# Two attention layers on one core: two pairs of heads per double cycle, scores side by side, and the second layer reading its input where it lies

## The chip, the core and the metric

One NeuronCore of a Trainium2 chip runs the whole kernel. The metric is the device time of one execution in microseconds (us).

## What is computed

32 graphs of 256 nodes with 256 features pass two layers. Each layer is masked self-attention with a residual and a LayerNorm; the first also normalises its input. In both, head size is 64.

```python
# layer 0: 8 heads; gamma, beta, bias
h = layernorm(x) * gamma + beta
q, k, v = split(h @ w_qkv.T)                  # 8 heads of 64
scores = where(adj | eye, q @ k.T * 64**-0.5, -1e9)
x = layernorm(x + softmax(scores) @ v @ w_out.T + b_out)
# layer 1: 4 heads, no norm of the input
q, k, v = x @ Wq, x @ Wk, x @ Wv              # 4 heads of 64
sim = where(adj, q @ k.T * 64**-0.5, -max)
x = layernorm(x + softmax(sim) @ v @ Wo + bo)
```

## The kernel before

**Numbers as two halves.** Each f32 operand of a product is split into two f16 parts, high and low, and a product is three matmuls (high by high, high by low, low by high). ScalarE (ACT) writes the high part (a copy to f16), VectorE (DVE) or GpSimd (POOL) the low part (the difference).

**The work of one graph** is 2 tiles of nodes by 2 of features, and a *pair of heads* is the unit: 4 pairs in layer 0, 2 in layer 1. For a pair, `scores` on TensorE (PE) makes 12 matmuls of 64 rows by 256 columns, one head in each half of the array (L1129); `mask_pair` on DVE adds the mask and takes the minimum (4 custom instructions, L989); `exponentials` on ACT (4, L798) write `prob`. The even head's probabilities are transposed on PE (`transpose_even`, 4 f32 transposes, L1144), then split by `even_high` (ACT, L777) and `even_low` (DVE, L967). The odd head's are split first (`odd_high`, ACT, L786; `odd_low`, DVE L975 or POOL L650 by the table `POOL_ODD`) and transposed by a DMA that SyncE (SP) issues (`oddT`, L499). `values` on PE (24 matmuls of 65 columns, L1168 to L1171) makes the sums, `invert_sums` and `normalise_pair` on DVE (L1001, L1013) the attention rows.

**Chunks.** Between pairs, PE does projection work in *chunks* of 12 matmuls of 256 columns or 6 of 512 (L1055): QK (queries and keys of one pair, of the next graph), V (values), OUT (the output product of an older graph; in layer 0 two slots, the first called `OUT_BEGIN`). Chunks alternate between two PSUM banks, and `work` waits until the chunk before the last is read (`work_read`, which `low_part` or `residual` on DVE raises after `high_part` on ACT has run). The tables `LAYER0.plan` and `LAYER1.plan` give the slot of each: layer 0 has 8 slots per graph, V, OUT_BEGIN, OUT, QK0, QK1, QK2, QK3, V; layer 1 has 4, QK0, QK1, V, OUT. Two slots go with each pair.

**Order.** Nothing is scheduled by a planner. Every engine has a function `iteration(it)`, one call per graph, which writes its instructions in order by hand; a semaphore wait stands in front of what depends on another engine. `pairs_back(it, p, lag)` names the pair `lag` pairs before pair p. On PE a pair's turn is `scores(p)`, `transpose_even(p-1)`, `values(p-2)`, two chunks. `over_graphs` unrolls the first and last iterations of each layer and loops over the rest, two graphs per turn. A graph's input is prepared two iterations ahead, its output product two behind, its last norm two or three behind.

**Data.** `mid` in SBUF holds all 32 graphs between the layers, and its last 12 graph places stage the weights at the start. A layer-1 graph is read from `mid` by two SP copies of 256 KB, to `x_in` (`load_input`) and `x_res` (`load_residual`). Layer 1's weights and the biases are loaded at the very start (L565 to L571) and split in iterations 1 and 2.

## Time and profile before

| | |
|---|---|
| device time, median of 3 runs | 972.55 us (971.17 to 972.58) |
| the profiled execution: its time, its span | 971.31 us, 969.6 us |
| PE busy, matmuls | 917.7 us, 95% (11904) |
| PE weight loads busy | 718.3 us, 74% |
| DVE busy | 865.6 us, 89% |
| ACT busy | 840.0 us, 87% |
| POOL busy | 721.7 us, 74% |
| granted PE clock, mean | 0.989 of 2.4 GHz |
| DMA, mean | 151.22 MB, 156 GB/s |

A matmul's busy time in the profile is longer than the step from its start to the next one's, since matmuls are pipelined; so PE is read here by the steps between starts. An instruction of DVE or ACT, too, starts a little before the one ahead of it has ended.

### The profile page before, as it was taken

The numbers are of one execution on the slowest core, as the hardware profiler recorded it, in microseconds if no ns is written. First come the engines' busy times: TensorE is split into PE (matmuls) and PEld (weight loads), VectorE is DVE, ScalarE is ACT, GpSimd is POOL, SyncE is SP. The second block draws the span as 40 slices with busy tenths as digits, with TensorE's granted clock in tenths as the row PEclk, the third lists the DMA queues.
The fourth block names the chain that finished last, engine by engine and source line by source line (L and its number), as shares of the span: only waits on it lengthen the run. The fifth ranks groups of instructions, "written<-read, shape, count | busy, mean of one in ns | idle before, by whom it ended". The sixth has DMA issues, their size and how long they took to land. (4 is left out here: it accounts for less than half of the span.)

```text
span 969.6 us, 36863 instructions
## 1 busy us (share of the span) xinstructions
PE 917.7 (95%) x11904; PEld 718.3 (74%) x11904; DVE 865.6 (89%) x2952; ACT 840.0 (87%) x1801; POOL 721.7 (74%) x875
## 2 busy tenths in 40 slices
PE   1899999999999999999999999999999999999983
PEld 1667777777777777777777777778788888888772
DVE  3789999999999999999999999888899999999983
ACT  3788998899889989988998898888899999999883
POOL 5567777777777777777777776587787878788763
PEclk9999999999999999999999999999999999999996
DMA  7357776666666666666666677789888888888884
GB/s 200 70 120 147 140 145 138 146 137 142 142 140 144 136 150 133 143 140 147 136 143 143 140 153 138 150 161 196 184 190 208 192 201 200 197 200 194 185 169 100
DMA packets 434231, 151.22 MB, mean 156 GB/s; under 512 B 392449, under 2 KB 421633, under 8 KB 434177
## 3 DMA queue, kind: packets, MB, share of 16 engines
q1 hardware_dynamic: 434176, 150.53, 72.1%
q8 instruction: 30, 0.49, 0.2%
q14 instruction: 25, 0.20, 0.1%
HBM read 24.64 MB, written 8.39 MB: 34 GB/s over the span
## 5 line engine op out<-in xcount | busy, mean ns | idle before, releaser
L989 DVE CUSTOM_DVE_ANT_0 score_ps<-score_ps,mask 128x256 f32<-128x256 f32 x768 | 302.9, 457 | 49.1 <-PE score_ps L1129 42.2
L798 ACT ACTIVATE prob<-score_ps,low_max 128x256 f32<-128x256 f32 x768 | 306.5, 475 | 4.3 <-DVE low_max L989 4.0
L1055 PE MATMUL work_ps<-hT,w_hi 128*128 128x256 f16 x1536 | 262.1, 275 | 22.5 <-DMA hT<-h_split 20.4
L1055 PE MATMUL work_ps<-hT,w_lo 128*128 128x256 f16 x768 | 210.8, 274 | 0.0
L1055 PEld LDWEIGHTS work_ps<-hT,w_hi 128*128 128x128 f16 x1536 | 141.5, 98 | 43.5 <-issue 21.7
L777 ACT ACTIVATE probT_hi<-probT_ps 128x512 f16<-128x512 f32 x192 | 114.6, 597 | 63.8 <-PE probT_ps L1144 59.0
L650 POOL TENSOR_TENSOR prob_split<-prob,prob_split 128x512 f16<-128x512 f32 x96 | 111.5, 1162 | 60.2 <-ACT prob_split L786 60.2
L1055 PE MATMUL work_ps<-wo_hi,attnT 128*128 128x256 f16 x768 | 142.6, 274 | 10.0 <-DMA attnT<-attn_split 6.6
L909 DVE SCALAR_TENSOR_TENSOR qk_lo<-work_ps,qk_hi 128x512 f16<-128x512 f32 x192 | 131.6, 686 | 14.1 <-ACT qk_hi L733 13.1
L733 ACT ACTIVATE qk_hi<-work_ps 128x512 f16<-128x512 f32 x192 | 116.2, 605 | 26.7 <-PE work_ps L1055 26.7
L634 POOL TENSOR_TENSOR attn_split<-attn,attn_split 128x512 f16<-128x512 f32 x96 | 113.6, 1184 | 29.6 <-ACT attn_split L768 29.4
L1055 PE MATMUL work_ps<-w_hi,hT 128*128 128x512 f16 (+1 forms) x512 | 133.8, 326 | 0.0
L1144 PE MATMUL probT_ps<-ident,prob 128*128 128x128 f32 x768 | 125.8, 286 | 4.5 <-DVE probT_lo L967 3.7
L967 DVE TENSOR_TENSOR probT_lo<-probT_ps,probT_hi 128x512 f16<-128x512 f32 x192 | 126.8, 660 | 0.4 <-ACT probT_hi L777 0.4
L661 POOL TENSOR_SCALAR mask<-adj_in 128x512 f32<-128x512 uint8 x64 | 124.3, 1941 | 0.0
L786 ACT ACTIVATE prob_split<-prob 128x512 f16<-128x512 f32 x192 | 122.8, 640 | 1.1
L1144 PEld LDWEIGHTS probT_ps<-ident,prob 128*128 128x128 f32 x768 | 80.5, 140 | 44.9 <-issue 41.5
L989 DVE DVE_READ_ACCUMULATOR2_ANT low_max<- 128x1 f32 x768 | 108.8, 142 | 0.0
L1129 PE MATMUL score_ps<-qk_hi 64*128 64x256 f16 x768 | 106.6, 274 | 0.0
L1055 PE MATMUL work_ps<-wo_lo,attnT 128*128 128x256 f16 x384 | 105.3, 274 | 0.0
L1129 PE MATMUL score_ps<-qk_lo,qk_hi 64*128 64x256 f16 x768 | 104.6, 269 | 0.0
L1129 PE MATMUL score_ps<-qk_hi,qk_lo 64*128 64x256 f16 x768 | 104.6, 269 | 0.0
(65 smaller groups left out, 2480.3 us busy)
## 6 DMA issues: line engine op xcount, KB each, us to landing
x_in<-in_x SPq DMA_DIRECT2D x32, 256.0 KB, 2.9
x_res<-in_x SPq DMA_DIRECT2D x32, 256.0 KB, 2.8
mid<-y_out SPq DMA_DIRECT2D x32, 256.0 KB, 2.5
x_in<-mid SPq DMA_DIRECT2D x32, 256.0 KB, 2.5
x_res<-mid SPq DMA_DIRECT2D x32, 256.0 KB, 2.5
out<-y_out SPq DMA_DIRECT2D x32, 256.0 KB, 2.5
adj_in<-in_adj SPq DMA_DIRECT2D x64, 64.0 KB, 2.1
oddT<-prob_split SPq DMA_TRANSPOSE x192, 3.3
```

The costliest lines, as they stand in the source:

```text
L634: nc.gpsimd.tensor_tensor(attn_split[b][:, :, 1, :], attn[b][:, :, :], attn_split[b][:, :, 0, :], ALU.subtract).then_inc(attn_lo_done, 1)
L661: nc.gpsimd.tensor_scalar(mask[g.par][:, :, :], adj_in[g.par][:, :, :], BIG, BIG, ALU.mult, ALU.subtract).then_inc(mask_raw if g.layer is ...
L733: e = nc.scalar.activation(qk_hi[:, qk_place(g, c.index), :], ps[:, :], ACT.Copy, scale=1 / WSCALE)
L777: nc.scalar.activation(probT_hi[p % 2][:, :, :], in_two(probT_ps), ACT.Copy).then_inc(probT_hi_done, 1)
L786: nc.scalar.activation(prob_split[p % 2][:, 0], prob[p % 2][1][:, :, :], ACT.Copy).then_inc(odd_hi_done, 1)
L798: e = nc.scalar.activation(prob[p % 2][b][:, qt, :], score_ps[p % 2][b][:, qt * NODES:(qt + 1) * NODES], ACT.Exp, bias=low_max[:, p % 2, b ...
L909: e = nc.vector.scalar_tensor_tensor(out=qk_lo[:, qk_place(g, c.index), :], in0=ps[:, :], scalar=1 / WSCALE, in1=qk_hi[:, qk_place(g, c.in ...
L967: nc.vector.tensor_tensor(probT_lo[p % 2][:, :, :], in_two(probT_ps), probT_hi[p % 2][:, :, :], ALU.subtract).then_inc(probT_lo_done, 1)
L989: e = nc.vector.tensor_tensor_reduce(sc, sc, mask[g.par][:, qt, :], -SCALE, BIG, ALU.add, ALU.min, low_max[:, p % 2, b, qt:qt + 1])
L1055: m = nc.tensor.matmul(dst, a, b, start=n == 0, stop=n == len(mms) - 1)
L1129: m = nc.tensor.matmul(score_ps[p % 2][b][:, qt * NODES:(qt + 1) * NODES], q[rows, at, qt * P:(qt + 1) * P], k[rows, at, NODES:], start=n ...
L1144: m = nc.tensor.transpose(probT_ps[:, at:at + P], prob[p % 2][0][:, qt, kt * P:(kt + 1) * P], ident[:, :])
```

## The change

**The double cycle.** On all five engines `iteration` is written anew. Two pairs p and p+1 form one unit. On PE both pairs' `scores` come first, one behind the other; then a chunk, the values of an older pair, the transposes of pair p (of this same cycle, where it was the pair before), two chunks, the values of the next older pair, the transposes of p+1, and a chunk. In layer 0 an iteration holds two such double cycles, in layer 1 one.

```diff
             def iteration(it):
-                for p in range(it.layer.pairs):
-                    scores(Graph(it, 0), p)
-                    transpose_even(*pairs_back(it, p, 1))
-                    values(*pairs_back(it, p, 2))
-                    works(it, 2 * p)
-                    works(it, 2 * p + 1)
+                if it.layer is LAYER0:
+                    for p in (0, 2):
+                        scores(Graph(it, 0), p)
+                        scores(Graph(it, 0), p + 1)
+                        works(it, 2 * p)
+                        values(*pairs_back(it, p, 2))
+                        transpose_even(Graph(it, 0), p)
+                        works(it, 2 * p + 1)
+                        works(it, 2 * p + 2)
+                        values(*pairs_back(it, p + 1, 2))
+                        transpose_even(Graph(it, 0), p + 1)
+                        works(it, 2 * p + 3)
+                else:
...
```

(The branch for layer 1 holds the same ten calls once, for p = 0.) DVE, the first part of a double cycle in layer 0, then in layer 1:

```diff
+                    for p in (0, 2):
+                        output_statistics(it, 2 * p - 2)
+                        mask_pair(Graph(it, 0), p)
+                        low_parts(it, 2 * p - 1)
+                        mask_pair(Graph(it, 0), p + 1)
+                        low_parts(it, 2 * p)
+                        split_weights(it, p)
+                        invert_sums(*pairs_back(it, p, 2))
+                        normalise_pair(*pairs_back(it, p, 2))
+                        even_low(Graph(it, 0), p)
+                        low_parts(it, 2 * p + 1)
+                        odd_low(Graph(it, 0), p)
...
+                    mask_pair(Graph(it, 0), p)
+                    low_parts(it, 2 * p - 1)
+                    odd_low(Graph(it, 0), p)
+                    invert_sums(*pairs_back(it, p, 2))
+                    low_parts(it, 2 * p)
+                    normalise_pair(*pairs_back(it, p, 2))
+                    mask_pair(Graph(it, 0), p + 1)
+                    output_statistics(it, 2 * p - 1)
+                    even_low(Graph(it, 0), p)
+                    low_parts(it, 2 * p + 1)
+                    invert_sums(*pairs_back(it, p + 1, 2))
```

ACT in layer 1:

```diff
+                    split_attentions(it, 0)
+                    exponentials(Graph(it, 0), p, 0)
+                    exponentials(Graph(it, 0), p, 1)
+                    high_parts(it, 2 * p)
+                    odd_high(Graph(it, 0), p)
+                    split_input(Graph(it, 2))
+                    even_high(Graph(it, 0), p)
+                    high_parts(it, 2 * p + 1)
+                    exponentials(Graph(it, 0), p + 1, 0)
+                    exponentials(Graph(it, 0), p + 1, 1)
```

POOL's mask for the next graph moves in layer 1 from the front of the iteration to behind the final norm's statistics.

**In place.** SP no longer copies `mid` for layer 1; ACT, POOL (low part and bias) read it.

```diff
-                if not g.live:
+                if not g.live or g.layer is LAYER1:
                     return
...
                 else:
-                    act.wait_ge(x_loaded[g.par], DMA * (g.turn + 1))
-                    source = x_in[g.par]
+                    wait_for_mid(act, g)
+                    source = mid_of(g)
```

**The late loads.** The biases and layer 1's weights are loaded after iteration -2, behind the first input's transpose, and split in four pieces during iteration 0.

```diff
+                if it.fixed and it.j == -2:
+                    load_late()
```

What moves, on the engines that wait for one another. PE at the head of layer 1's loop, before; `score_ps` is a pair's scores, `probT_ps` the transposed even head:

```order
L1122 ISA [waits work_read]
L1129 MATMUL score_ps<-qk_hi 128x256 [waits probs]
...
L1129 MATMUL score_ps<-qk_hi,qk_lo 128x256 x2
L1138 ISA
L1140 ISA [waits probs]
L1144 MATMUL probT_ps<-ident,prob 128x128 [waits probT_lo_done]
```

and of the change:

```order
L1166 MATMUL score_ps<-qk_hi,qk_lo 128x256 x2
L1157 REGISTER_ALU
L1159 REGISTER_ALU [waits work_read]
L1166 MATMUL score_ps<-qk_hi 128x256 [waits probs]
...
L1166 MATMUL score_ps<-qk_hi,qk_lo 128x256 x2
L1136 ISA
L1144 ISA [waits work_read]
L1092 MATMUL work_ps<-hT,w_hi 128x256 [waits hT_loaded1]
```

The second pair's scores stand directly behind the first's, and a chunk, not the transposes, follows them. DVE in layer 1's loop, from the end of the first pair's masking to the second low part of queries and keys, before (`qk_lo` is that low part, `probT_lo` the even head's):

```order
L926 SCALAR_TENSOR_TENSOR y1<-work_ps0,x_res1 128x512 [waits finished]
...
L1001 RECIPROCAL inv_sum<-value_ps 128x4 [waits values_done]
L967 TENSOR_TENSOR probT_lo1<-probT_ps,probT_hi1 128x512 [waits probT_hi_done]
...
L1013 TENSOR_TENSOR attn1<-value_ps,inv_sum 128x2x128 [waits attn_lo_done,inv_done]
...
L909 SCALAR_TENSOR_TENSOR qk_lo<-work_ps1,qk_hi 128x512 [waits work_hi_done]
...
L989 ISA score_ps10,low_max<-score_ps10,mask0 128x256 [waits scores_done]
...
L909 SCALAR_TENSOR_TENSOR qk_lo<-work_ps0,qk_hi 128x512 [waits work_hi_done]
```

and of the change:

```order
L951 SCALAR_TENSOR_TENSOR y1<-work_ps0,x_res1 128x512 [waits finished]
...
L1026 RECIPROCAL inv_sum<-value_ps 128x4 [waits values_done]
L932 ISA
L934 SCALAR_TENSOR_TENSOR qk_lo<-work_ps1,qk_hi 128x512 [waits work_hi_done]
...
L1038 TENSOR_TENSOR attn1<-value_ps,inv_sum 128x2x128 [waits attn_lo_done,inv_done]
...
L1014 ISA score_ps10,low_max<-score_ps10,mask0 128x256 [waits scores_done]
...
L992 TENSOR_TENSOR probT_lo0<-probT_ps,probT_hi0 128x512 [waits probT_hi_done]
L932 REGISTER_ALU
L934 SCALAR_TENSOR_TENSOR qk_lo<-work_ps0,qk_hi 128x512 [waits work_hi_done]
```

The even head's low part has moved from ahead of the second masking to behind it, and is now that of this cycle's pair; the second `qk_lo` stands behind it.

## Rows read from the trace of the kernel before

**Rows 1.** PE timeline, layer 0, one pair: start us, us, engine, line, operation.

```profile
305.06 0.27 PE L1055 MATMUL work_ps<-hT,w_lo 128*128 128x256 f16 x1
305.26 0.28 PE L1129 MATMUL score_ps<-qk_hi 64*128 64x256 f16 x2
...
305.82 0.27 PE L1129 MATMUL score_ps<-qk_hi,qk_lo 64*128 64x256 f16 x2
306.02 0.66 PE L1144 MATMUL probT_ps<-ident,prob 128*128 128x128 f32 x4
306.51 0.19 PE L1168 MATMUL value_ps<-v_hi,probT_hi 128*128 128x65 f16 x1
...
307.24 0.38 PE L1055 MATMUL work_ps<-hT,w_hi 128*128 128x256 f16 x2
```

**Rows 2.** POOL's mask instruction, steady stretch of layer 0, then of layer 1.

```profile
L661 POOL TENSOR_SCALAR mask<-adj_in x25: 1918/1926/1932, 102.4 to 559.0; 128x512 f32<-128x512 uint8 x25
```

```profile
L661 POOL TENSOR_SCALAR mask<-adj_in x21: 1924/1929/1940, 715.8 to 907.4; 128x512 f32<-128x512 uint8 x21
```

**Rows 3.** Windows: engines' busy us, clock, DMA share, GB/s; layer 0, layer 1, ramp.

```profile
368.70:406.80 38.10, 37.83 (x496) 28.98 (x493) 35.30 (x125) 34.48 (x75) 29.19 (x38) 1.00 0.65 141
763.60:782.70 19.10, 19.08 (x259) 15.64 (x257) 18.30 (x63) 17.55 (x39) 15.53 (x19) 1.00 0.86 199
24.00:83.00 59.00, 53.23 (x621) 39.22 (x620) 49.59 (x161) 48.00 (x101) 38.54 (x43) 0.94 0.52 103
```

**Rows 4.** PE timeline, layer 0, from the V chunk to OUT_BEGIN.

```profile
412.76 0.38 PE L1055 MATMUL work_ps<-w_hi,hT 128*128 128x512 f16 x1
413.35 0.27 PE L1055 MATMUL work_ps<-wo_hi,attnT 128*128 128x256 f16 x1 [0.21 <-DVE v_lo L914]
```

**Rows 5.** PE timeline near the end: transposes that follow a chunk.

```profile
947.90 0.60 PE L1144 MATMUL probT_ps<-ident,prob 128*128 128x128 f32 x4
```

**Rows 6.** Timeline, layer 1: a pair's first scores on PE, then DVE.

```profile
764.19 0.28 PE L1129 MATMUL score_ps<-qk_hi 64*128 64x256 f16 x2
```

```profile
765.21 0.43 DVE L989 CUSTOM_DVE_ANT_0 score_ps<-score_ps,mask 128x256 f32<-128x256 f32 x1 [0.47 <-PE score_ps L1129]
...
766.71 0.69 DVE L926 SCALAR_TENSOR_TENSOR y<-work_ps,x_res 128x512 f32<-128x512 f32 x1
...
768.18 0.66 DVE L967 TENSOR_TENSOR probT_lo<-probT_ps,probT_hi 128x512 f16<-128x512 f32 x1
...
769.22 0.68 DVE L909 SCALAR_TENSOR_TENSOR qk_lo<-work_ps,qk_hi 128x512 f16<-128x512 f32 x1
```

**Rows 7.** Timeline at the start: a low part on DVE, and the chunk that waited for it.

```profile
24.86 0.69 DVE L909 SCALAR_TENSOR_TENSOR qk_lo<-work_ps,qk_hi 128x512 f16<-128x512 f32 x1 [0.92 <-ACT qk_hi L733]
...
25.61 0.28 PE L1055 MATMUL work_ps<-hT,w_hi 128*128 128x256 f16 x1
```

**Rows 8.** Timeline, layer 0: ACT's exponentials behind a masking that began at 410.93.

```profile
410.93 0.42 DVE L989 CUSTOM_DVE_ANT_0 score_ps<-score_ps,mask 128x256 f32<-128x256 f32 x1
```

```profile
411.91 1.60 ACT L798 ACTIVATE prob<-score_ps,low_max 128x256 f32<-128x256 f32 x4 [0.15 <-DVE low_max L989]
```

**Rows 9.** POOL timeline, layer 1: input's low part, odd low part, statistics, bias.

```profile
768.39 1.16 POOL L625 TENSOR_TENSOR h_split<-x_in,h_split 128x512 f16<-128x512 f32 x1 [1.71 <-ACT h_split L757]
...
772.12 1.28 POOL L686 TENSOR_TENSOR x_res<-x_res,bias 128x512 f32<-128x512 f32 x1
```

**Rows 10.** DVE's odd low part: ns min/median/max, layer 0, then layer 1.

```profile
L975 DVE TENSOR_TENSOR prob_split<-prob,prob_split x50: 680/681/683, 100.7 to 566.7; 128x512 f16<-128x512 f32 x50
```

```profile
L975 DVE TENSOR_TENSOR prob_split<-prob,prob_split x22: 682/819/903, 716.1 to 918.0; 128x512 f16<-128x512 f32 x22
```

**Rows 11.** The first input transpose's issue, PE's first matmul, and the median landing in layer 0.

```profile
15.14 1.36 SPq L471 DMA_TRANSPOSE hT<-h_split  x1
```

```profile
19.86 0.37 PE L1055 MATMUL work_ps<-hT,w_hi 128*128 128x256 f16 x1 [19.86 <-DMA hT<-h_split]
```

```profile
hT<-h_split SPq DMA_TRANSPOSE x25, 3.1
```

More of the change, by code:

```diff
@@ L165, in pairs_back @@
 def pairs_back(it, p, lag):
-    if p >= lag:
-        return Graph(it, 0), p - lag
-    last = Graph(it, -1)
-    return last, p - lag + last.layer.pairs
+    g, p = Graph(it, 0), p - lag
+    while p < 0:
+        g = Graph(it, g.t - 1)
+        p += g.layer.pairs
+    return g, p
 def finished_graph(it):
@@ L205, in slot_chunks @@
 def slot_chunks(it, slot):
-    return chunks(it, slot) if slot >= 0 else chunks(it.before(), it.before().layer.heads + slot)
+    while slot < 0:
+        it = it.before()
+        slot += it.layer.heads
+    return chunks(it, slot)
 def due(count):
@@ L413, in v_head, with by_chunk, wait_for_mid @@
             return flat[:, kt * ly.heads + head, 0:width]
-        def by_chunk(tile):
-            return tile[:, :, :].rearrange("p t (e n) -> p t e n", n=P)
+        def by_chunk(rows):
+            return rows.rearrange("p t (e n) -> p t e n", n=P)
+        def wait_for_mid(eng, g):
+            if g.it.fixed:
+                eng.wait_ge(stored[g.par], DMA * (g.index // 2 + 1))
+                if g.index > PEEL:
+                    for b in range(2):
+                        eng.wait_ge(stored[b], DMA * GRAPHS // 2)
         block = ctx.enter_context(nc.Block())
@@ L452, in load_residual @@
             def load_residual(g):
-                if not g.live:
+                if not g.live or g.layer is LAYER1:
                     return
@@ L845, in iteration @@
                 if it.layer is LAYER0:
-                    for p in range(it.layer.pairs):
-                        now, before = (Graph(it, 0), p), pairs_back(it, p, 1)
-                        high_parts(it, 2 * p - 1)
+                    for p in (0, 2):
+                        if p == 2:
+                            split_attention(last, 1)
+                        exponentials(Graph(it, 0), p, 0)
+                        exponentials(Graph(it, 0), p, 1)
                         split_weights(it, p)
-                        if p == 1:
-                            norm_input(Graph(it, 2))
+                        high_parts(it, 2 * p)
@@ L857, in iteration @@
                         if p == 2:
                             split_input(Graph(it, 2))
-                        even_high(*before)
-                        exponentials(*now, 0)
-                        exponentials(*now, 1)
-                        high_parts(it, 2 * p)
-                        odd_high(*now)
-                        if p == 2:
-                            split_attention(last, 1)
-                else:
-                    for p in range(it.layer.pairs):
-                        now, before = (Graph(it, 0), p), pairs_back(it, p, 1)
-                        if p == 0:
-                            split_attentions(it, 0)
+                        high_parts(it, 2 * p + 2)
@@ L1179, in iteration @@
             def iteration(it):
-                for p in range(it.layer.pairs):
+                if it.layer is LAYER0:
+                    for p in (0, 2):
+                        scores(Graph(it, 0), p)
[8 more added lines that the diff above has]
+                        works(it, 2 * p + 3)
+                else:
+                    p = 0
                     scores(Graph(it, 0), p)
-                    transpose_even(*pairs_back(it, p, 1))
+                    scores(Graph(it, 0), p + 1)
+                    works(it, 2 * p)
                     values(*pairs_back(it, p, 2))
-                    works(it, 2 * p)
+                    transpose_even(Graph(it, 0), p)
                     works(it, 2 * p + 1)
+                    values(*pairs_back(it, p + 1, 2))
+                    works(it, 2 * p + 2)
+                    transpose_even(Graph(it, 0), p + 1)
+                    works(it, 2 * p + 3)
             pe.wait_ge(constants, 6)
```

214 lines of the change are left out of this document (107 added, 107 removed).

## The prediction

> **What bounds the kernel now.** I read the engines' busy shares first: PE 95%, DVE 89%, ACT 87%. That ranks them but proves no bound, since a matmul's busy time overlaps the next. So I went to the timeline of one pair on PE and counted steps between starts [rows 1]. Six steps of 256 columns make the scores (two half-tile matmuls in each), five of them in 305.82 - 305.26 = 0.56: 0.11 a step, so a chunk of 12 takes 1.31. From the last chunk matmul to the first score it is 0.20, that is 0.09 more than its step; from the last score to the first transpose 0.20, again 0.09 too much. The scores with that exit take 0.76, the transposes 0.49, the values 0.73. A pair with two chunks is then 0.09 + 0.76 + 0.49 + 0.73 + 2.62 = 4.69; a graph has four such pairs in layer 0 (18.76) and two in layer 1 (9.38). The measured periods are (559.0 - 102.4)/24 = 19.03 and (907.4 - 715.8)/20 = 9.58 [rows 2]. So PE works without a gap but for 0.27 and 0.20 us per graph. In layer 0 the gap has a place: the step into OUT_BEGIN is 0.59 where 0.22 is the length of the V matmul ahead of it; PE waits for DVE's low part of V [rows 4]. PE is the bound; but DVE is busy 35.30 of 38.10 us in layer 0 and 18.30 of 19.10 in layer 1 [rows 3], so whatever PE gains, DVE is next.
>
> **Part 1, scores side by side.** The array's change from full tiles to half tiles and back costs 0.09 + 0.09 = 0.18 us per visit, and there is a visit per pair: 192. The change makes one visit serve two pairs, so 96 go: 17.3 us, all on PE's path. PE's own need falls to 18.40 per graph in layer 0 and 9.20 in layer 1.
>
> **Part 2, transposes behind values.** The transposes now follow a 65-column matmul, which no row shows. Behind a chunk the four are busy 0.60, behind scores 0.66 [rows 1, 5]: some 0.05 less, since part of the change of tiles was paid there. Against it stands that an f32 weight load may not hide behind a values matmul. Bounds per pair: 0.05 gained to 0.05 lost, the same loading shown bare; over 192 pairs -10 to +10 us. I take zero, between two rows equally near.
>
> **Part 3, layer 0's steady iterations.** Put a double cycle's first score at 0. PE: two sets of scores to 1.43, chunk to 2.74, values to 3.47, transposes to 3.96, chunk to 5.27, chunk to 6.58, values to 7.31, transposes to 7.80, chunk to 9.11, entry 0.09. DVE begins to mask 1.02 after the first score [rows 6]; a masking takes 1.50 (765.21 to 766.71), the `qk_lo` ahead of one its whole 0.68, and from the start of `qk_lo` to the chunk it releases are 0.75 [rows 7]. In the first double cycle the V low part is done by 3.1 and OUT_BEGIN comes at 3.96: today's 0.27 goes. In the second, DVE has mask, `qk_lo`, mask, `qk_lo` ahead of QK3's bank: 1.02 + 1.50 + 0.68 + 1.50 + 0.75 = 5.45, where PE would be there at 5.27. A new stall of 0.18. The iteration becomes 18.40 + 0.18 = 18.58, a gain of 0.45; with 29 steady iterations (three belong to the ramp) 13.1 us.
>
> **Part 4, layer 1.** Here the chain on DVE is longer. Between the first masking and the second `qk_lo` stand y, its statistics and the reciprocal (766.71 to 768.18, 1.47), `qk_lo` 0.68, mask 1.50, and then `probT_lo`, the aggregation and `attn` (768.18 to 769.22, 1.04), only in another order: 1.02 + 1.50 + 1.47 + 0.68 + 1.50 + 1.04 + 0.75 = 7.96 [rows 6, 7]. PE wants its last chunk at 7.80. A stall of 0.16, and as the next scores follow that chunk, the chain closes on itself: period 9.20 + 0.16 = 9.36, a gain of 0.22. With 31 iterations 6.8 us. The wait now in front of the second transposes, for `probT_lo` of this cycle's first pair, falls inside the same 0.16. POOL's mask moves late. ACT starts the exponentials 0.98 after the masking and needs 1.60 for them [rows 8], then some 1.1 for `qk_hi` and the odd high part (estimated from the 0.60 to 0.68 that a 512-column instruction takes), so POOL starts its odd low part about 3.6 after the masking; odd part, input part and statistics take 3.73 (768.39 to 772.12, where they stood in a row too) and the mask 1.93 [rows 2, 9]. The next graph's mask is there 9.3 after this one's use, just in time at 9.36. That is the thinnest cover of the plan.
>
> **Part 5, `mid` in place.** SP loses 64 copies of 256 KB and ACT and POOL a wait; the instructions keep their shapes. The copies landed long before their use in every steady turn and DMA was at 0.86, not full [rows 3]: worth nothing on the path. What hides it is PE. If PE did not, it would be the DMA share that is freed.
>
> **Part 6, start and ramp.** The first input transpose was issued at 15.14 and PE began at 19.86, 4.72 later; the median transpose lands in 3.1 [rows 11]. Ahead of it SP had sent the late loads, which now come behind it. I take 1.4 of the 1.6. In the ramp (24 to 83) PE is busy 53.23 of 59 us with a mean clock of 0.94 [rows 3]: at the 1.2 GHz level for 7 us of it, behind gaps. The weight split moves from iterations 1 and 2, where work is dense, to iteration 0; but the second transposes of a double cycle now follow right behind the first ones' chunks, with no product work yet to fill in. Bounds: 4 gained, 3 lost; I take 1.5 gained. The tail I leave as it is.
>
> **The sum.** 13.1 + 6.8 + 1.4 + 1.5 = 22.8. The profiled execution took 971.3; that less 22.8 is 948.5. The median of the runs stands 1.2 above the profiled one, so 949.7; I say **950**.
>
> **Rivals.**
> *PE runs free.* If my DVE chains are 0.2 too long, the 0.18 and 0.16 do not appear: 29 x 0.18 + 31 x 0.16 = 10.2 less, and the transposes' 0.05 may come on top in part: **938**. For it: PE's stalls now are small. Against: 18.30 of 19.10 on DVE leaves 0.4 per graph now and 0.2 then.
> *The gain is eaten on DVE.* Each double cycle loses 0.24 more than I found (two hand-overs of 0.1 or so), 89 steady double cycles: 21 us, **972**, no change.
> *Slower: the transposes wait for the exponentials.* Before, a transpose had a whole pair's turn (4.69) more. Now the first needs 1.02 + 0.98 [rows 8] + half of 1.60 + some 0.1 = 2.90 and is wanted at 3.47; layer 1's second needs its masking at 4.97, so 6.8, and is wanted at 7.31. The slack is 0.5. It decides once ACT comes to the exponentials more than 0.5 late, as behind one pair of norm instructions (1.1). At 0.9 late each double cycle stalls 0.4: 89 x 0.4 = 36 us, **985**. ACT is busy 17.55 of 19.10 [rows 3], in a fixed order; against it speaks that the long ones stand behind the second pair's exponentials.
> *Slower: DVE held by POOL.* In layer 1 DVE's odd low part (two inputs in SBUF) runs beside POOL's mask instruction of 1.93 us. Its time there is 682 to 903 ns against 681 in layer 0 [rows 2, 10]: stretched by 0.22 at most. Were it held until the mask instruction ends, it would lose some 1.4 in the new order, 1.0 after DVE's slack: 31 us, **980**. The Trainium skill's page "SBUF — State Buffer", section "SBUF: two separate sides", says just that: whichever of the two starts first has the shared port pair for its whole instruction and the other fully blocks. By that rule the sum would be 980; the trace shows a stretch, not a block, so I go by the trace.
> *It does not do what it says.* If the second set of scores waited (for `probs` or `work_read`), the visit would be long, not double: 17.3 less gain, **967**. Both waits are for work a full cycle old.
>
> **How the numbers follow.** Forecast 0.60 (944 to 957, the range of part 2's half and the ramp), PE free 0.15, eaten 0.07, exponentials 0.12, POOL 0.03, not as said 0.03. A difference under 0.2% (1.9 us) can't be told from none here. Faster: 0.60 + 0.15 + 0.03 = 0.78; same 0.07; slower 0.15. The range 936 to 972 leaves out the two slower cases and a sliver below.
>
> **What would show it.** Right: in the trace of the changed kernel the gap between a pair's last score and the next pair's first is a plain step of 0.11; one 0.20 on each side per two pairs; POOL's masks every 18.6 and 9.36; OUT_BEGIN's 0.59 gone; a wait of PE's last chunk in layer 1 for `qk_lo`, about 0.15; PE's first matmul at about 18.5. Wrong: `probT_ps` on PE waiting for ACT's `prob` in every cycle (the exponentials); DVE's masking waiting for POOL's mask (part 4's cover); DVE's `prob_split` above 1 us (POOL's hold); a first transpose 0.1 or more behind the last values matmul (part 2).

## The result, and the profile after

The changed kernel takes 962.53 us (median of 4 runs, 961.46 to 963.54) where the kernel before, on the same chip, takes 972.57: a ratio of 0.9902, 95% interval 0.989 to 0.9915. The gain is 10.0 us; the forecast was 22.8. The profiled execution took 963.18 us with a span of 961.4, 8.2 below the span of before. Engines of the changed kernel, from its page:

```profile
PE 903.9 (94%) x11904; PEld 732.7 (76%) x11904; DVE 868.7 (90%) x2954; ACT 826.0 (86%) x1803; POOL 729.4 (76%) x875
```

The matmuls are the same 11904. POOL's mask instruction of the changed kernel, in the stretches that [rows 2] show of before:

```profile
L671 POOL TENSOR_SCALAR mask<-adj_in x25: 1922/1929/1931, 110.9 to 552.5; 128x512 f32<-128x512 uint8 x25
L671 POOL TENSOR_SCALAR mask<-adj_in x20: 1928/1929/1930, 715.4 to 901.8; 128x512 f32<-128x512 uint8 x20
```

Layer 0: (552.5 - 110.9)/24 = 18.40 us a graph where it was 19.03; between DVE's first maskings of two graphs it is 18.39. Layer 1: (901.8 - 715.4)/19 = 9.81 where it was 9.58; one of the intervals there is 10.42, the others are 9.77 to 9.80. So the first layer gained more than forecast (18.58), and the second got slower. Windows of the changed kernel, to be read against [rows 3]: layer 0, two graphs of layer 1, ramp, and the layer change:

```profile
368.70:405.50 36.80, 36.80 (x491) 29.76 (x489) 35.33 (x124) 33.77 (x75) 29.79 (x38) 1.00 0.68 146
774.70:794.20 19.50, 19.09 (x258) 15.70 (x257) 18.32 (x63) 17.16 (x40) 15.65 (x18) 1.00 0.67 141
24.00:83.00 59.00, 52.06 (x621) 39.55 (x619) 50.68 (x170) 47.50 (x104) 34.48 (x39) 0.94 0.55 103
590.00:680.00 90.00, 82.67 (x1098) 69.02 (x1096) 75.01 (x253) 71.05 (x156) 58.41 (x65) 0.98 0.75 128
```

and of before at the layer change:

```profile
590.00:680.00 90.00, 88.82 (x1186) 71.24 (x1185) 79.51 (x274) 77.52 (x170) 63.72 (x68) 1.00 0.86 163
```

In layer 0 PE is busy all 36.80 us of 36.80. In layer 1 it was busy 19.08 of 19.10 and is now 19.09 of 19.50: it waits. At the layer change it loses some 6 us of busy time. DMA's share in layer 1 fell from 0.86 to 0.67 with the copies.

The span cut at DVE's first masking of graphs 0, 3, 29, 36 and 61 (counted through both layers, so that 32 is the first graph of layer 1), worked out from the traces, for five kernels (the last three are experiments told below):

```
                          start  0..3   3..29  29..36  36..61  tail   span
before                    29.3   58.3   494.2   95.6   241.9   50.3   969.6
changed                   28.2   58.7   479.9  101.0   245.6   47.9   961.4
single pairs throughout   29.0   55.9   494.2   95.4   239.7   49.4   963.6
layer 1 in single pairs   29.3   58.6   479.4   97.8   240.7   48.4   954.3
attention before output   28.1   57.6   479.7  101.3   237.8   48.5   953.0
```

Against before the changed kernel gains 14.2 in steady layer 0, 1.1 at the start and 2.4 in the tail, and gives back 5.4 at the layer change, 3.7 in steady layer 1 and 0.4 in the ramp. Each row is one execution. Over all kernels here with the changed kernel's layer 0 and the late loads, the start is 27.9 to 29.3, the ramp (graphs 0 to 3) 57.0 to 59.0 and the tail 46.9 to 51.2, so differences of 1 to 2 us in one of these three columns are not told from chance. PE's first matmul is steadier: 18.38 for 19.86; it is 18.3 to 18.8 in all kernels with the late loads but one (19.61), and 19.9 to 20.0 in the three without.

**Layer 0.** PE timeline of the changed kernel, one double cycle's head; a line can stand for two matmuls:

```profile
409.02 0.27 PE L1166 MATMUL score_ps<-qk_hi,qk_lo 64*128 64x256 f16 x2
...
410.00 0.27 PE L1166 MATMUL score_ps<-qk_hi,qk_lo 64*128 64x256 f16 x2
410.21 0.39 PE L1092 MATMUL work_ps<-hT,w_hi 128*128 128x256 f16 x2
...
412.23 0.19 PE L1208 MATMUL value_ps<-v_hi,oddT 128*128 128x65 f16 x1
412.26 0.63 PE L1181 MATMUL probT_ps<-ident,prob 128*128 128x128 f32 x4
412.73 0.38 PE L1092 MATMUL work_ps<-hT,w_hi 128*128 128x256 f16 x2
```

Scores follow scores without a step longer than 0.11, and the way in and the way out (steps of 0.20 for 0.11) are paid once for two pairs [rows 1]. The transposes start 0.03 behind the last values matmul and take 0.47, where they took 0.49: behind values they cost nothing. The step into OUT_BEGIN is a plain 0.11; its gap [rows 4] is gone. DVE and PE in the second double cycle, whose first score starts at 408.79: the low part between the two maskings, the one behind them, and PE's step into QK3, which waits for it:

```profile
411.32 0.68 DVE L934 SCALAR_TENSOR_TENSOR qk_lo<-work_ps,qk_hi 128x512 f16<-128x512 f32 x1
411.92 0.42 DVE L1014 CUSTOM_DVE_ANT_0 score_ps<-score_ps,mask 128x256 f32<-128x256 f32 x1
...
413.41 0.68 DVE L934 SCALAR_TENSOR_TENSOR qk_lo<-work_ps,qk_hi 128x512 f16<-128x512 f32 x1
```

```profile
413.93 0.27 PE L1092 MATMUL work_ps<-hT,w_lo 128*128 128x256 f16 x1
414.15 0.39 PE L1092 MATMUL work_ps<-hT,w_hi 128*128 128x256 f16 x2
```

The step from the low part to the masking is 0.60, not the 0.68 of the sum in part 3. The step into QK3 is 0.22 where a plain one is 0.11, in every steady turn: the stall is where part 3 had it, at 0.11 instead of 0.18. Nothing else waits, so PE's own need is 18.39 - 0.11 = 18.28, a little under the 18.40 of part 1. PE's busy time (36.80 of 36.80) does not show the stall, since the matmul ahead covers it.

**Layer 1.** The changed kernel's waits between 720 and 920 us (engine, line, releaser, us, times, longest):

```profile
POOL prob_split L660 <- ACT prob_split L802: 34.3, 21, 2.1
...
DVE score_ps L1014 <- POOL mask L671: 9.0, 20, 0.5
```

DVE's masking waits for POOL's mask once per graph, which it never did in this stretch before. The timeline of one turn, DVE, ACT and POOL:

```profile
776.90 0.43 DVE L1014 CUSTOM_DVE_ANT_0 score_ps<-score_ps,mask 128x256 f32<-128x256 f32 x1 [0.46 <-POOL mask L671]
...
777.89 1.59 ACT L814 ACTIVATE prob<-score_ps,low_max 128x256 f32<-128x256 f32 x4 [1.18 <-DVE low_max L1014]
...
779.86 0.64 ACT L802 ACTIVATE prob_split<-prob 128x512 f16<-128x512 f32 x1
...
780.57 1.16 POOL L660 TENSOR_TENSOR prob_split<-prob,prob_split 128x512 f16<-128x512 f32 x1 [1.61 <-ACT prob_split L802]
...
784.45 1.93 POOL L671 TENSOR_SCALAR mask<-adj_in 128x512 f32<-128x512 uint8 x1
```

```profile
786.67 0.43 DVE L1014 CUSTOM_DVE_ANT_0 score_ps<-score_ps,mask 128x256 f32<-128x256 f32 x1 [0.46 <-POOL mask L671]
```

That is a closed loop of 9.77 us: masking to POOL's odd low part 3.67; that, the input part and the statistics 3.88; the mask to the next masking 786.67 - 784.45 = 2.22. Part 4 had it as 3.6 + 3.73 + 1.93 = 9.3 and called it the thinnest cover. It is the loop that sets the period here; the experiments show that two more lie right beside it.

**Layer change.** The changed kernel: an odd transpose that SP issues late, then PE's values that wait, once for this transpose and once for `attn`.

```profile
605.53 2.43 SPq L502 DMA_TRANSPOSE oddT<-prob_split  x1
...
609.52 0.27 PE L1092 MATMUL work_ps<-wo_hi,attnT 128*128 128x256 f16 x1
610.95 0.19 PE L1205 MATMUL value_ps<-v_hi,probT_hi 128*128 128x65 f16 x1 [1.16 <-issue]
```

```profile
619.54 0.19 PE L1205 MATMUL value_ps<-v_hi,probT_hi 128*128 128x65 f16 x1 [1.90 <-DVE attn L1038]
```

The profile names no releaser for the first wait, but the transpose landed 5.3 us after its issue, at 610.8, where 3.2 is the median of that stretch. The last iteration of layer 0 has no chunks for QK2 and QK3, so in the double cycle the values come earlier than their inputs. Right behind these two gaps the granted clock is 0.50 from 619.7 to 623.1, the 1.2 GHz level, where it is 1.00 in the kernel before; half speed for 3.4 us is 1.7 us lost at most, by estimate.

### The profile page after: what moved, and what is told of

It reads as the page before. It is cut to its first block and busy times, and to the rows that moved or that the text cites. A ratio compares the mean times of both kernels' runs of the same rounds, so it can differ in the third digit from the quotient of the medians.

```text
span 961.4 us, 36895 instructions
## 1 busy us (share of the span) xinstructions
PE 903.9 (94%) x11904; PEld 732.7 (76%) x11904; DVE 868.7 (90%) x2954; ACT 826.0 (86%) x1803; POOL 729.4 (76%) x875
## 5 line engine op out<-in xcount | busy, mean ns | idle before, releaser
L814 ACT ACTIVATE prob<-score_ps,low_max 128x256 f32<-128x256 f32 x768 | 306.8, 479 | 52.6 <-DVE low_max L1014 51.2
L1092 PE MATMUL work_ps<-hT,w_hi 128*128 128x256 f16 x1536 | 265.6, 275 | 23.3 <-DMA hT<-h_split 23.1
L1092 PEld LDWEIGHTS work_ps<-hT,w_hi 128*128 128x128 f16 x1536 | 143.6, 98 | 59.0 <-issue 35.1
L1092 PE MATMUL work_ps<-wo_hi,attnT 128*128 128x256 f16 x768 | 138.9, 276 | 3.8 <-DMA attnT<-attn_split 3.6
L992 DVE TENSOR_TENSOR probT_lo<-probT_ps,probT_hi 128x512 f16<-128x512 f32 x192 | 129.6, 675 | 6.6 <-ACT probT_hi L793 5.3
L1181 PE MATMUL probT_ps<-ident,prob 128*128 128x128 f32 x768 | 122.7, 283 | 5.1 <-DVE probT_lo L992 4.5
L644 POOL TENSOR_TENSOR attn_split<-attn,attn_split 128x512 f16<-128x512 f32 x96 | 111.5, 1161 | 7.0 <-ACT attn_split L784 6.4
L1205 PE MATMUL value_ps<-v_hi,probT_hi 128*128 128x65 f16 x768 | 89.0, 194 | 18.0 <-DVE attn L1038 9.7
```

The costliest lines, as they stand in the source:

```text
L644: nc.gpsimd.tensor_tensor(attn_split[b][:, :, 1, :], attn[b][:, :, :], attn_split[b][:, :, 0, :], ALU.subtract).then_inc(attn_lo_done, 1)
L814: e = nc.scalar.activation(prob[p % 2][b][:, qt, :], score_ps[p % 2][b][:, qt * NODES:(qt + 1) * NODES], ACT.Exp, bias=low_max[:, p % 2, b ...
L992: nc.vector.tensor_tensor(probT_lo[p % 2][:, :, :], in_two(probT_ps), probT_hi[p % 2][:, :, :], ALU.subtract).then_inc(probT_lo_done, 1)
L1092: m = nc.tensor.matmul(dst, a, b, start=n == 0, stop=n == len(mms) - 1)
L1181: m = nc.tensor.transpose(probT_ps[:, at:at + P], prob[p % 2][0][:, qt, kt * P:(kt + 1) * P], ident[:, :])
```

## The experiments

All ratios are to the kernel before on the same chip, with 95% intervals; a figure per iteration comes from the trace. The first four undo or move one thing each in the changed kernel.

**Mask earlier on POOL** (layer 1):

```diff
+                    masks(it)
                     odd_low(Graph(it, 0), 0)
                     split_input(after_next)
                     finish_statistics(finished_graph(it))
-                    masks(it)
```

> The change, but in layer 1 POOL makes the next graph's mask before its odd low part, where it now stands idle some 1.6 us, and not behind the final norm's statistics. Theory: layer 1's period of 9.80 is a loop over POOL (masking on DVE, exponentials and odd high part on ACT, odd low part, input, statistics and mask on POOL, masking); out of it, the period falls to the next bound, my DVE chain at 9.36 to 9.45. 31 iterations by 0.35 to 0.44 are 11 to 14 us: 949 to 952 us. Rival: the 9.80 is the DVE chain in front of the last chunk, or the in-place reads; then the mask's wait only moves and the time stays at 962.

Measured 969.53 us (ratio 0.9982, 0.9966 to 0.9997): 7 us slower than the changed kernel, which neither the theory nor the rival had, with some 9.98 us a graph. Its waits between 720 and 920 us:

```profile
POOL mask L671 <- DMA adj_in<-in_adj: 18.9, 20, 1.2
PEld work_ps L1092 <- DMA hT<-h_split: 13.7, 19, 1.0
```

DVE waits for no mask any more, but POOL's mask now waits for the adjacency, whose load SP issues behind an odd transpose, and everything behind the mask in POOL's order is late. One loop was exchanged for another, through SP's queue.

**One visit per pair** (layer 0): a chunk between the two score sets.

```diff
                         scores(Graph(it, 0), p)
-                        scores(Graph(it, 0), p + 1)
                         works(it, 2 * p)
+                        scores(Graph(it, 0), p + 1)
```

> The change, but on PE a chunk stands between the two sets of scores, so that the array changes its tiles once per pair again. Theory: 0.18 us for each of the two double cycles in layer 0, period 18.39 to 18.75, 11.5 us over 32 graphs; in layer 1, where POOL is the bound, PE has 0.6 us to spare and nothing changes: 974 us. Rival: layer 0's gain came from the waits that went (OUT_BEGIN's 0.27) and the rest of the order, and the change of tiles is hidden: under 18.5, 964 us.

Measured 972.01 us (0.9993, 0.9981 to 1.0006), near the theory's 974; layer 0 takes 18.69 a graph and layer 1 is unchanged. Two more visits cost 0.30 together, where part 1 had 0.36. The steps on PE say why: every way in and every way out is again 0.09 longer than a plain step, so a visit costs its 0.18, but the stall of 0.11 ahead of QK3 is gone (that step is 0.11 in every turn). Layer 0's gain of 19.03 - 18.39 = 0.64 is then made of 0.36 for the visits, 0.27 for OUT_BEGIN's gap and some 0.1 for the transposes and smaller steps, less the stall of 0.11.

**Copies back** (layer 1 reads `x_in` and `x_res` again):

```diff
-                    wait_for_mid(act, g)
-                    source = mid_of(g)
+                    act.wait_ge(x_loaded[g.par], DMA * (g.turn + 1))
+                    source = x_in[g.par][:, :, :]
...
```

> The change, but layer 1's input and residual are copied from mid again by SP, 64 copies of 256 KB, at the places that the first layer's loads have. Theory: the copies were hidden; within 2 us of the change, 961 to 965, with layer 1's period at 9.80. Rival: reading mid in place slows ACT or POOL or adds waits in their queues, and is what made layer 1 slower: 9.6 or less, 956 us.

Measured 966.38 us (0.995, 0.9934 to 0.9966), above the 961 to 965 of the theory and clear of the changed kernel: the copies cost some 3.9 us. Steady layer 1 is at 9.76 as without them, so in the steady turns they are hidden. Where the cost lies is open: the trace is of the fastest run (964.69), and in it only the tail is clearly longer (51.2 for 47.9).

**Late loads at the start again:**

```diff
-                if it.fixed and it.j == -2:
-                    load_late()
...
             sp.dma_start(stage_o0, wo0.rearrange(by_row, p=P)).then_inc(out_weights_loaded, DMA)
+            load_late()
             over_graphs(sp, iteration)
```

> The change, but the biases and layer 1's weights are loaded at the very start again, ahead of the first input transpose. Theory: that transpose shares the DMA engines with 1 MB of loads and lands 1.4 us later, PE starts at 19.8 and not 18.4, and all that follows shifts: 963.9 us. Rival: the ramp swallows it, 962.5.

Measured 966.1 us (0.993, 0.9903 to 0.9956; single runs from 960.9 to 966.7): the interval overlaps the changed kernel's, so the cost is not clear of noise. In the trace PE's first matmul comes at 20.04 instead of 18.38 and the first masking at 30.85 instead of 28.22.

**The mask and its input first.** Of the next four runs two open the new loop, one edits the layer change, and one joins the two.

```diff
                     p = 0
+                    load_adjacency(Graph(it, 2))
...
-                    load_adjacency(Graph(it, 2))
...
-                    odd_low(Graph(it, 0), 0)
+                    masks(it)
                     split_input(after_next)
+                    odd_low(Graph(it, 0), 0)
                     finish_statistics(finished_graph(it))
-                    masks(it)
...
-                    odd_high(Graph(it, 0), p)
                     split_input(Graph(it, 2))
+                    odd_high(Graph(it, 0), p)
```

> Layer 1's order changed so that no hand-over is late: SP loads the adjacency first in the iteration, POOL makes the mask in the 1.6 us in which it waits for ACT's odd high part, then the input's low part, then the odd low part; ACT makes the input's high part ahead of the odd one. Theory (9.80 is POOL's mask loop; e1's 9.95 is the same loop closed over the adjacency's load behind the odd transposes on SP): both are gone, layer 1 falls to the DVE chain in front of the last chunk, 9.36 to 9.45; 31 iterations by 0.35 to 0.44: 949 to 952 us. Rival: DVE or ACT itself can't go below 9.75 (they were 0.94 busy): 962.

Measured 964.03 us (0.9911, 0.9895 to 0.9928), 9.91 a graph: no wait for masks or adjacency, and no gain, so the theory fell. (The rival, that DVE or ACT can't go below 9.75, falls with a later run at 9.49.) Timeline of this run, POOL's bias addition and DVE's odd low part beside it:

```profile
780.31 1.27 POOL L702 TENSOR_TENSOR x_res<-mid,bias 128x512 f32<-128x512 f32 x1
780.74 1.39 DVE L1000 TENSOR_TENSOR prob_split<-prob,prob_split 128x512 f16<-128x512 f32 x1
```

and over 740 to 920 us (ns min/median/max), to be read against [rows 10]:

```profile
L1000 DVE TENSOR_TENSOR prob_split<-prob,prob_split x19: 1225/1390/1407, 741.1 to 919.2; 128x512 f16<-128x512 f32 x19
```

DVE's instruction ends 0.55 behind POOL's, and alone it takes 0.68: it was held while POOL's ran, but for 0.13. By the rule of the Trainium skill's page "SBUF — State Buffer", section "SBUF: two separate sides", whichever of the two starts first has the shared port pair for its whole instruction; here the trace agrees.

**Mask and adjacency only** (the same, with POOL's odd low part ahead of the input part, and ACT as in the changed kernel).

> e1 with the adjacency loaded first in SP's iteration, nothing else. Theory: the adjacency no longer holds the mask, but the mask pushes the input's low part 0.35 us back, the input's transpose lands at 10.9 after the first score where the next QK chunk wants it at 10.8, so layer 1 is at 9.5 to 9.6: 954 to 957 us. Rival: e1's wait for the input's transpose was a consequence of its late mask only: 9.4 as in e5. Second rival: 9.9 stays, as something else than the adjacency held e1: 969.

Measured 962.83 us (0.989, 0.9871 to 0.9909), 9.81 a graph, with DVE's odd low part at 1.23 to 1.31 beside the bias addition. The second layer stays where it was; neither the theory (9.5 to 9.6) nor the rivals had that.

**Store last** (layer 0, SP):

```diff
+                        transpose_odd(Graph(it, 0), p + 1)
                         if p == 2:
                             store(finished_graph(it))
-                        transpose_odd(Graph(it, 0), p + 1)
```

> The change, but in layer 0 SP stores the finished graph behind the last odd transpose, not ahead of it. Theory: in the last iterations of layer 0 that transpose was issued late (605.5) behind a store that waits for ACT's output, and PE waited 1.4 us for it; the stretch from graph 29 to 36 takes 101.0 us against 95.6 before, and 1 to 2 us of these 5.4 come back; steady stretches stay: 961 us. Rival: the stretch is short of chunks (no QK2 and QK3) and PE waits whatever SP does: 962.5.

Measured 961.81 us (0.9886, 0.9863 to 0.9909), not told from the changed kernel. Graphs 29 to 36 take 100.1 in place of 101.0, but two kernels above without this edit, the late loads at the start and the mask with its input first, have 99.2 and 99.1; and PE still waits 1.8 us for odd transposes in that stretch. The theory isn't shown.

**The mask and its input first, with the store last:**

> e5 and e7 together: 948 to 951 us if both theories hold, layer 1 at 9.4 and the stretch from graph 29 to 36 at 99; as e5 if the store is nothing.

Measured 963.15 us (0.9905, 0.9888 to 0.9921), 9.90 a graph: the two edits don't add up to a gain (948 to 951 was the theory).

**Bias later on POOL**, from the run with the mask and its input first:

```diff
                     masks(it)
+                    add_bias(last)
                     split_input(after_next)
                     odd_low(Graph(it, 0), 0)
                     finish_statistics(finished_graph(it))
-                    add_bias(last)
```

> The changed kernel with both loops of the second layer opened at once: SP issues the adjacency load ahead of the odd transposes and ScalarE's split of the input stands ahead of odd_high (as in the run that moved the input of the mask first), and GpSimd's order in the second layer is attention split, masks, bias add, split of the input, odd_low, statistics, so that its mask waits for nothing late and its bias add of two SBUF inputs no longer stands where VectorE wants its odd_low. Theory (the second layer's 9.78 us is GpSimd's loop, and beside it VectorE's split was held by the bias add): VectorE's odd_low takes 0.68 to 0.85 us again in place of 1.39, the second layer runs at VectorE's chain of 9.36 to 9.45 us an iteration, some 10 to 13 us below the changed kernel in all: 949 to 954 us. Rival (something else than GpSimd's place sets the second layer, the load of hT or VectorE's own work): the iteration stays at 9.7 to 9.9 us and the time at 960 to 965.

Measured 964.14 us (0.9917, 0.99 to 0.9934), 9.84 a graph: the theory fell in its number. DVE's odd low part is back at 0.68, so the hold was real and was not the bound. The timeline of this run shows what is, on ACT and POOL:

```profile
785.50 1.09 ACT L759 ACTIVATE y_out<-y,y_stats_nmr,y_stats_rstd 128x256 f32<-128x256 f32 x2 [0.88 <-POOL y_stats_nmr L611]
786.50 0.61 ACT L784 ACTIVATE attn_split<-attn 128x512 f16<-128x512 f32 x1
...
787.19 1.16 POOL L644 TENSOR_TENSOR attn_split<-attn,attn_split 128x512 f16<-128x512 f32 x1 [1.81 <-ACT attn_split L784]
```

ACT's output waits for POOL's statistics; behind the output stands ACT's split of an attention that DVE finished 2.8 us before; and POOL, with its mask and all else behind it, waits 1.81 for that split. This is a third loop, through POOL and ACT.

**Bias later, with the store last:**

> As the run with the bias add later, and with the first layer's store issued behind the last odd transpose. Theory: about 1 us below it, from the layer change alone (95 to 100 us between graph 29 and graph 36 in place of 101). Rival (the layer change costs by the single pairs, not by the queue): equal to it.

Measured 963.96 us (0.9921, 0.9904 to 0.9937): equal, as the rival said.

**Attention before output** on ACT, in addition to the bias later; the output of the iteration before is written at the head of the next, behind the split:

```diff
                     split_attentions(it, 0)
+                    if Graph(it, -1).layer is LAYER1:
+                        finish_output(finished_graph(it.before()), (0, 1))
...
-                    finish_output(finished_graph(it), (0, 1))
+                    if it.fixed and it.j == LAST_J:
+                        finish_output(finished_graph(it), (0, 1))
```

> As the run with the bias add later, with ScalarE's split of the attention ahead of its two output activations in the second layer, so that GpSimd's attention split no longer waits through them for GpSimd's own statistics. Theory (that loop of 9.83 us is the last one): the second layer at VectorE's chain of 9.36 to 9.5 us an iteration, GpSimd's wait for ScalarE's attention split below 0.3 us in place of 1.8, and 952 to 956 us. Rival (yet another place holds it): 9.7 to 9.9 us an iteration and 962 to 965 us.

Measured 954.54 us (0.9812, 0.9796 to 0.9829): 9.6 us below the run with the bias later and 8.0 below the changed kernel. POOL's mask in this run, and its wait for ACT's split over 720 to 920 us:

```profile
L671 POOL TENSOR_SCALAR mask<-adj_in x21: 1925/1929/1937, 715.1 to 904.9; 128x512 f32<-128x512 uint8 x21
```

```profile
POOL attn_split L644 <- ACT attn_split L784: 25.1, 21, 1.5
```

(904.9 - 715.1)/20 = 9.49 a graph. The wait is 1.2 us a graph where it was 1.8, not under 0.3 as I expected; with the time down by 9.6, what is left of it is most likely POOL's spare time. The loop was the bound, and it is open. What PE waits for now is what part 4 had: DVE's low part of queries and keys ahead of the last chunk.

```profile
787.62 0.69 DVE L937 SCALAR_TENSOR_TENSOR qk_lo<-work_ps,qk_hi 128x512 f16<-128x512 f32 x1
...
788.44 0.28 PE L1095 MATMUL work_ps<-wo_hi,attnT 128*128 128x256 f16 x1
```

That chunk starts 0.22 or 0.29 behind the last transpose where a plain step is 0.11, so the stall is 0.11 to 0.18 for the expected 0.16. This run carries all the edits before it; the edit of ACT's order alone, on the changed kernel, was not tried, so how much of the 8.0 each loop holds by itself is not shown.

**Single pairs throughout:** the order of the kernel before on all engines, with the reading in place, the late loads, and the split of layer 1's weights in iteration 0.

```diff
-                        scores(Graph(it, 0), p)
-                        scores(Graph(it, 0), p + 1)
-                        works(it, 2 * p)
...
+                for p in range(it.layer.pairs):
+                    scores(Graph(it, 0), p)
+                    transpose_even(*pairs_back(it, p, 1))
+                    values(*pairs_back(it, p, 2))
+                    works(it, 2 * p)
+                    works(it, 2 * p + 1)
...
```

> The kernel before with its own cycle of single pairs on every engine, and from the change only the second layer's reading of the resident result in place and the later constant loads. Theory (all of the gain in the steady first layer is the double cycle's): 971 us, 1 to 2 us below the kernel before from the start alone, with 19.0 us an iteration in the first layer and 9.6 in the second. Rival (reading in place carries a part of the gain): 965 us or less, with the second layer below 9.5 us.

Measured 965.85 us (0.9935, 0.9919 to 0.9952): neither theory. 6.5 us of the gain come without the double cycle. Layer 0 runs at its old 19.03; layer 1 takes 9.52 a graph for 9.58. The table above has the rest: 2.4 in the ramp, 2.2 in graphs 36 to 61 (1.2 of them the shorter steady turns, the rest one long interval at the end that did not come), 1.0 in the tail, 0.4 at the start. In the ramp the clock is at the 1.2 GHz level for 3.4 us, in the kernel before for 6.8.

**The same with the loads at the start** (`load_late` moved as above; the split in iteration 0 stays, which the expectation overlooked):

> As the run with single pairs throughout, with the constants and the second layer's weights loaded at the start as in the kernel before, so that of the change only the reading in place is left. Theory (late loads carry what they carried in the changed kernel, 3 to 4 us, and reading in place the rest): 968 to 970 us, 3 us below the kernel before. Rival (reading in place carries it all): 965 to 966.5 us, as with the late loads.

Measured 967.47 us (0.9941, 0.992 to 0.9961), below the 968 to 970 expected. It gains 5.1 on its kernel before, the run ahead 6.5 on its own; the intervals overlap, so the 1.4 between them, the worth of the late loads, is not clear of noise. Graphs 0 to 3 take 55.9 here too, so the ramp's 2.4 is not the late loads' but most likely the earlier weight split's, which was not tried alone. The steady turns of layer 1 take 9.52 here too, so these 0.06 a graph, some 2 us over the layer, go with the reading in place.

**Layer 1 in single pairs**, layer 0 as in the changed kernel:

```diff
                 else:
-                    p = 0
-                    scores(Graph(it, 0), p)
-                    scores(Graph(it, 0), p + 1)
...
+                    for p in range(it.layer.pairs):
+                        scores(Graph(it, 0), p)
+                        if p or Graph(it, -1).layer is LAYER1:
+                            transpose_even(*pairs_back(it, p, 1))
+                        values(*pairs_back(it, p, 2))
+                        works(it, 2 * p)
+                        works(it, 2 * p + 1)
...
```

The other engines' layer-1 orders go back to single pairs likewise.

> The first layer of the changed kernel, and the second layer in the cycle of single pairs that the kernel before has (with the resident result read in place). Theory (the second layer's double cycle costs time, since it closes GpSimd's and ScalarE's loops, and in single pairs the iteration is 9.5 us): 18.39 us an iteration in the first layer, 9.5 to 9.6 in the second, and about 6 us below the changed kernel: 955 to 958 us. Rival (the second layer's double cycle costs nothing, and its 9.78 comes from reading in place): 9.8 us an iteration and 961 to 964 us.

Measured 955.74 us (0.9822, 0.9805 to 0.9838), 6.8 below the changed kernel, with 9.54 a graph in layer 1: as the theory had it. Of the 7.1 us between the spans, 4.9 are graphs 36 to 61 and 3.2 the layer change, less some 1 lost at the start. Its layer 1 is also as fast as the double cycle's with the loops open (9.54 and 9.49 a graph, 955.74 and 954.54 us with overlapping intervals): in the second layer the double cycle is worth 0.05 a graph at most.

**The same with the store last:**

> As the run with the second layer in single pairs, with the first layer's store issued behind the last odd transpose. Theory (the layer change hangs on SP's queue by 1 us): 1 us below it. Rival (no part in it): equal.

Measured 952.66 us (0.9791, 0.9773 to 0.9809), the fastest kernel here, 3.1 below the one without the edit where 1 was expected. Of the 3.5 between the two spans 2.4 lie at the start and in the ramp, where chance differences are as large, and 0.7 in the layer change.

**Attention before output, with the store last:**

> As the run with ScalarE's attention split ahead of its output (954.54 us), with the first layer's store issued behind the last odd transpose. Theory (the late odd transpose at the layer change costs 1 us, and what the single-pairs run showed beyond that is the spread of start and layer change from run to run): 952.5 to 954.5 us, with 9.48 us an iteration in the second layer. Rival (the edit is worth 3 us wherever the second layer has no loop left): 950.5 to 952 us.

Measured 954.27 us (0.9825, 0.981 to 0.984; 5 runs): equal to the one without. The edit is worth 3.1, 0.9, 0.7, 0.3 and 0.2 in five pairs of kernels, so no worth of its own is shown.

## Why the prediction was right for the first layer and wrong for the second

The gain is 10.0 us of the 22.8 forecast. The time lies in the range given with the rivals (936 to 972) but outside the forecast's own 944 to 957, and the wide range held it by luck: no rival named what happened. Only one of the signs of being wrong did, DVE's masking waiting for POOL's mask, and it had neither a price nor a chance.

**Parts 1 and 3, layer 0: right, low by 1.1.** 14.2 us over the 26 steady graphs. The visit costs its 0.18, OUT_BEGIN's gap went, and the new stall ahead of QK3 is there. The stall is 0.11 for 0.18, since part 3's chain was made of instruction lengths (0.68) where the step on DVE is 0.60; PE's own need is 18.28 for 18.40.

**Part 2, transposes:** 0.47 for 0.49, so 0.02 gained per pair where I took zero, inside the bounds.

**Part 4, layer 1: the step that failed.** I had DVE's chain at 9.36 and, beside it, POOL's at 9.3, "just in time". POOL's is 9.77: 0.15 more in its own three steps, 0.07 in the way to it, and 0.29 between the mask instruction's end and the masking, which I had at nothing without a reason. So instead of 6.8 gained (over 31 iterations), 3.7 were lost (over the 25 of the table), 10.5 us of the 14.6 by which the sum was off against the span. DVE's chain itself was sized nearly right: with the loops open, the double cycle runs at 9.49, and the stall at its last chunk is 0.11 to 0.18 for 0.16.

**Layer change: not in the sum.** I had priced steady iterations and let the forms between them pass as if they were steady. It cost 5.4 us. The run with layer 1 in single pairs gets back 3.2 of it, so somewhat more than half is layer 1's first double cycles and the rest layer 0's last, as far as single traces tell: among the kernels with both double cycles this stretch takes 99.1 to 101.3.

**Part 5, in place:** taken as nothing, and it is not nothing. In single pairs the steady second layer goes from 9.58 to 9.52 with it; in the changed kernel the POOL loop hides that, but putting the copies back costs 3.9 us outside the steady turns. What in the copies costs this is open. **Part 6:** PE began 1.48 earlier for 1.4 taken. The ramp's gain was there (2.4 in single pairs, for 1.5) and the double cycle took it back, 2.8. The tail's 2.4 was not foreseen, and most of it is spread.

**The rivals.** PE free: not quite, as the stall of 0.11 shows. "Eaten on DVE" had the kind of loss and the wrong engine: layer 1 lost 0.42 per double cycle more than forecast (9.78 for 9.36), on POOL, and layer 0 nothing. The transposes don't wait for the exponentials in any steady turn, but they do outside them. Over the whole changed kernel:

```profile
PEld probT_ps L1181 <- ACT prob L814: 6.3, 6, 3.4
```

The 3.4 are in the ramp, at 33.8, where the kernel before waited 2.2; so part of what the double cycle took from the ramp may lie there, which no run tests. DVE held by POOL: by 0.05 at most in the steady turns of the changed kernel (682 to 727 ns), but the hold it rests on showed up as soon as POOL's instruction beside it was one with two inputs in SBUF.

## What to carry to other kernels

Where every engine has its order by hand, look for the longest closed loop through several engines and not for the busiest engine: here it set the second layer's period of 9.78, in which PE, the busiest engine, waits some 0.5. A loop at 9.3 beside one at 9.36 is no cover. Walk each loop all the way round, with starts taken from one timeline and the hand-overs (0.1 to 0.3 each) in it. When a period does not move as one wait after another is removed, follow one turn back through what stands ahead in each queue: here the last place held an instruction queued behind another that waited for the very engine it served. And price the iterations that are not steady by themselves.

## What the runs showed of the hardware

- DVE's subtraction with two inputs in SBUF takes 0.68 us. Started 0.43 into POOL's bias addition (two inputs in SBUF, 1.27) it took 1.39, and started 0.15 into it, 1.67: over all traces here it ends 1.81 to 1.83 behind POOL's start in 109 such pairs of 110 (1.95 in the other).
- Beside POOL's mask instruction (one uint8 input, 1.93) it was never held to the end, but it was held in that instruction's first 0.48 us. With layer 1 in single pairs, and in the changed kernel:

```profile
779.88 1.93 POOL L673 TENSOR_SCALAR mask<-adj_in 128x512 f32<-128x512 uint8 x1
779.95 1.09 DVE L1001 TENSOR_TENSOR prob_split<-prob,prob_split 128x512 f16<-128x512 f32 x1
```

```profile
813.81 1.93 POOL L671 TENSOR_SCALAR mask<-adj_in 128x512 f32<-128x512 uint8 x1
814.24 0.73 DVE L1000 TENSOR_TENSOR prob_split<-prob,prob_split 128x512 f16<-128x512 f32 x1
```

  Both end 1.16 behind the mask's start, and so (1.15 to 1.17) do all 221 in the traces that start less than 0.48 behind it. Started later, it takes its 0.68. It is the mask instruction that holds it and not the bias addition that stands ahead of it in the first case, for in the second none does.
- Going from full to half tiles of the array costs 0.09 us, and going back 0.09, in the three kernels whose steps were counted (a step of 0.20 for 0.11 each); nothing between two sets of half tiles.
